# Expert outputs of a mixture-of-experts layer, added into sums in DRAM by accumulating indirect DMAs

### What does this kernel compute?

```python
h = tok(x, scharr)                                    # (8, 256, 256): gray image, two 3x3 filters, sum of magnitudes / 2
h = layernorm(h + long_convolution(h, ...))           # along each image's rows, by a kernel of 64 decays
xf = h.reshape(2048, 256)                             # one token per image row
gates = softmax(relu(xf @ Wr1 + br1) @ Wr2 + br2)     # 8 experts
tg, ti = top_k(gates, 2); tg = softmax(tg / 2)        # two experts for each token, and their weights
out = silu(xf @ Ws1 + bs1) @ Ws2 + bs2                # the shared expert, 256 -> 1024 -> 256
for e in range(8):
    he = silu(xf @ We1[e] + be1[e]) @ We2[e] + be2[e]
    out = out + sum(tg * (ti == e), -1)[:, None] * he
return layernorm(h + out)
```

### Which lines change?

The gate of each token is written behind its row in `rows_d` (256 values and two more: the first choice's gate, and what is added to it for the second), so that a gather brings it along, and VectorE multiplies the rows of y by it in their slot. `acc_d` in DRAM holds one sum for each token, started with the shared expert's output and h (units 0 to 4) or h alone, and the sends add to it. Unused rows of a slot go to rows behind the tokens'. Each send waits for the one before. In a slot GpSimd gathers ahead of its second low part, and copies the indices that VectorE copied before. The tail loads the 8 images' sums, one DMA each, and `mix` is gone from VectorE and GpSimd.

```diff
@@ sync
+            def start_sums(b):
+                rows = hln if b >= FIRST else acc
+                if b < FIRST:
+                    sp.wait_ge(s_y, b + 1)
+                sp.dma_start(of_image(acc_d, b), rows[:, 2 * b:2 * b + 2, :]).then_inc(s_start, 16)
+
             sp.wait_ge(s_pos, 1)
             load_w1(1, expert_of(0))
+            sp.wait_ge(s_gate_rows, 1)
+            sp.dma_start(rows_d[:, M:M + K_TOP].rearrange("(t p) k -> p t k", p=P), gate_rows[:]
+                         ).then_inc(keep["s_rows_d"], 16)
+            for b in range(FIRST, B):
+                start_sums(b)
             slot(0, 0)
+            for b in range(FIRST - 1):
+                start_sums(b)
             slot(1, 1)
+            start_sums(FIRST - 1)
...
-                for k in range(K_TOP):
-                    r0 = SLOTS * T + k * TOKENS + b * L
-                    sp.dma_start(rows[buffer][:, 2 * k:2 * k + 2, :],
-                                 ys_d[r0:r0 + L, :].rearrange("(j p) c -> p j c", p=P)).then_inc(s_rows[buffer], 16)
+            sp.wait_ge(s_sent, 32 * SLOTS)
+            for b in RETURN:
+                sp.dma_start(acc[:, 2 * b:2 * b + 2, :], of_image(acc_d, b)).then_inc(s_back[b], 16)
@@ gpsimd
-            def send(s, par):
-
-                for j in range(2):
-                    pool.indirect_dma_start(ys_d, bass.IndirectOffsetOnAxis(ap=place_now[:, par, j:j + 1].bitcast(U32), axis=0),
-                                            y[:, par, j, :], None).then_inc(s_sent[par], 16)
+            def send(par, j):
+
+                pool.indirect_dma_start(acc_d, bass.IndirectOffsetOnAxis(ap=place_now[:, par, j:j + 1].bitcast(U32), axis=0),
+                                        y[:, par, j, :], None, compute_op=ALU.add).then_inc(s_sent, 16)
...
-            def slot(s, par, ahead=True):
-                pool.wait_ge(s_y, FIRST + s - 1)
+            def slot(s, par, ahead=True, first=False):
                 if ahead:
                     pool.wait_ge(s_xt, s + 1)
+                    pool.wait_ge(s_gates, 2 * s + 2)
+                    pool.tensor_copy(source_now[:, par, :], sources[:, bass.ds(s + 2, 1), :]).then_inc(s_source_now, 1)
                     pool.wait_ge(s_source_now, s - 1)
+                if not first:
+                    pool.wait_ge(s_sent, 32 * s - 96)
+                pool.tensor_copy(place_now[:, par, :], places[:, bass.ds(s - 2, 1), :]).then_inc(s_place_now, 1)
+                pool.wait_ge(s_place_now, s - 1)
+                pool.wait_ge(s_y, FIRST + s - 1)
+                if first and par == 0:
+                    pool.wait_ge(s_start, 16 * B)
+                else:
+                    pool.wait_ge(s_sent, 32 * s - 64)
                 lo(FIRST + s, 1 - par, (0,))
-                send(s - 2, par)
-                lo(FIRST + s, 1 - par, (1,))
+                send(par, 0)
                 if ahead:
                     gather(s + 2, par, source_now[:, par, :])
+                pool.wait_ge(s_sent, 32 * s - 48)
+                lo(FIRST + s, 1 - par, (1,))
+                send(par, 1)
+
+            def last_send(s, par):
+                pool.wait_ge(s_sent, 32 * s - 32)
...
+                pool.wait_ge(s_y, FIRST + s + 1)
+                for j in range(2):
+                    pool.wait_ge(s_sent, 32 * s + 16 * j)
+                    send(par, j)
@@ vector
             def y_slot(s, par, first=False):
                 dve.wait_ge(s_g2, FIRST + s + 1)
                 if not first:
-                    dve.wait_ge(s_sent[par], 16 * s - 16 * par)
-                dve.tensor_copy(place_now[:, par, :], places[:, bass.ds(s, 1), :])
+                    dve.wait_ge(s_sent, 32 * s - 32)
                 e = dve.value_load(slot_e[0:1, bass.ds(s, 1)], min_val=0, max_val=E - 1)
                 dve.tensor_tensor(y[:, par], G2[1 - par].rearrange("p (j c) -> p j c", j=2),
-                                  b2_rows[:, bass.ds(e, 1), :].broadcast_to([P, 2, M]), ALU.add).then_inc(s_y, 1)
+                                  b2_rows[:, bass.ds(e, 1), :].broadcast_to([P, 2, M]), ALU.add).then_inc(s_summed, 1)
+                dve.wait_ge(s_summed, s + 1)
+                for j in range(2):
+                    ts = dve.tensor_scalar(y[:, par, j, :], y[:, par, j, :], gates[:, bass.ds(s, 1), j], None, ALU.mult)
+                ts.then_inc(s_y, 1)
...
+            def gate(s, par):
+
+                for j in range(2):
+                    dve.scalar_tensor_tensor(gates[:, bass.ds(s, 1), j], xs[:, par, j, M + 1:M + 2], second[:, bass.ds(s, 1), j],
+                                             xs[:, par, j, M:M + 1], ALU.mult, ALU.add).then_inc(s_gates, 1)
...
-            mix(0)
-            mix(1)
-            y_shared(LAST, FIRST, hln)
-            mix(2)
-            mix(3)
-            dve.wait_ge(s_mix, 4 * 4)
-            moments(*range(8))
+            for b in range(FIRST):
+                dve.wait_ge(s_back[b], 16)
+                moments(2 * b, 2 * b + 1)
+            dve.wait_ge(s_back[FIRST], 16)
+            y_shared(LAST, FIRST, acc)
+            dve.wait_ge(s_y, LAST + 1)
+            moments(10, 11)
             h1l(UNITS - 1, (UNITS - 1) % 2, (1, 3))
-            mix(4)
             scale(0)
-            mix(5)
...
```

More of the change, by code:

```diff
@@ L49 @@
 SLOT_TILES = SLOTS * T // P
-SMALL = EARLY + 2 * P + E * E + 1 + SLOT_TILES
+SMALL = EARLY + 2 * P + E * E + 2
 PARAMS = (("log_dt", MP), ("A_log", 1), ("taps", 18), ("seam_taps", 2), ("C_re", 2 * N_STATE))
@@ L77, in shape_constants @@
     small = np.concatenate([np.stack(bands + [row == col, ramp], 1).reshape(P, -1), seam.reshape(P, -1),
-                            1 - is_lo, is_lo, row < col, np.ones((P, P)), upto, pos,
-                            np.arange(SLOT_TILES) * P + pos], 1)
+                            1 - is_lo, is_lo, row < col, np.ones((P, P)), upto, pos, TOKENS + pos], 1)
     return np.ascontiguousarray(dft.reshape(P, -1), np.float32), np.ascontiguousarray(small, np.float32)
@@ L236, in _ @@
                 sp.wait_ge(s_ln, g + 1)
-                sp.dma_start(A["rows_d"][g * W2:(g + 1) * W2, :].rearrange("(t p) m -> p t m", p=P),
+                sp.dma_start(A["rows_d"][g * W2:(g + 1) * W2, 0:M].rearrange("(t p) m -> p t m", p=P),
                              hln[:, 4 * g:4 * g + 4, :]).then_inc(keep["s_rows_d"], 16)
@@ L692, in experts @@
     OWN = small[:, END:END + 1]
-    EMPTY = small[:, END + 1:]
+    TRASH = small[:, END + 1:END + 2]
     with ExitStack() as ctx:
@@ L707, in experts @@
         h1_hi, h1_lo = sb("h1_hi", [P, 2, IC, T], F32R), sb("h1_lo", [P, 2, IC, T], F32R)
-        xs, y = sb("xs", [P, 2, 2, M]), sb("y", [P, 2, 2, M])
+        xs, y = sb("xs", [P, 2, 2, M + K_TOP]), sb("y", [P, 2, 2, M])
+        second, gates = sb("second", [P, SLOTS, 2]), sb("gates", [P, SLOTS, 2])
+        gate_rows = sb("gate_rows", [P, TILES, K_TOP])
         places, sources = sb("places", [P, SLOTS, 2], I32), sb("sources", [P, SLOTS, 2], I32)
         place_now, source_now = sb("place_now", [P, 2, 2], I32), sb("source_now", [P, 2, 2], I32)
-        raw1_rows = raw1[:].rearrange("p c (r m) -> p c r m", m=M)
-        rows = [raw1_rows[:, 0], raw1_rows[:, 1], raw2[:, 0:4, :], raw2[:, 4:8, :],
-                xs[:].rearrange("p a j m -> p (a j) m")]
         acc = sb("acc", [P, TILES, M])
@@ L724, in experts @@
         col, col2 = rt("col", (P, TILES)), rt("col2", (P, TILES))
-        gate_w = rt("gate_w", (P, 2, TILES))
         rev = rt("rev", (P, E))
@@ L749, in experts @@
         s_in_tile, s_in_row, s_inverse = sem("s_in_tile"), sem("s_in_row"), sem("s_inverse")
-        s_source, s_source_now = sem("s_source"), sem("s_source_now")
+        s_source, s_source_now, s_place_now = sem("s_source"), sem("s_source_now"), sem("s_place_now")
         s_w1h, s_w1l, s_w2h, s_w2l = sem("s_w1h"), sem("s_w1l"), sem("s_w2h"), sem("s_w2l")
@@ L760, in experts @@
         s_y = sem("s_y2")
-        s_sent = [sem("s_sent0"), sem("s_sent1")]
-        s_rows = [sem(f"s_rows2_{i}") for i in range(len(rows))]
-        s_mix, s_mix2, s_weighed = sem("s_mix"), sem("s_mix2"), sem("s_weighed")
+        s_sent = sem("s_sent")
+        s_gate_rows, s_gates, s_start, s_summed = sem("s_gate_rows"), sem("s_gates"), sem("s_start"), sem("s_summed")
+        s_back = [sem(f"s_back{b}") for b in range(B)]
         s_done = sem("s_done")
@@ L771, in experts @@
         INVERSE = 256 + 2 * E
-        rows_d, ys_d = A["rows_d"], A["ys_d"]
-        BATCHES = ((0, 4), (4, 6), (6, 7), (7, 8))
+        rows_d, acc_d = A["rows_d"], A["acc_d"]
+        BATCHES = ((0, 5), (5, 6), (6, 7), (7, 8))
         ACT_BATCHES = 2
-        POOL_IMAGES = (6, 7)
         block = ctx.enter_context(nc.Block())
[L780 to L786, removed]
+        RETURN = (0, 1, 2, 3, 4, 5, 6, 7)
         @block.sync
@@ L807, in slot, with of_image @@
                 load_w2(s + 1, expert_of(s))
+            def of_image(table, b):
```

(96 more changed lines are left out.)

### Where does the old version spend its time?

One profiled execution on the slowest core, in us unless ns is written; L12 is line 12 of the kernel. 1 busy time (PEld: TensorE's weight loads), 2 busy tenths in 40 slices (PEclk: granted clock), 3 DMA queues, 4 the chain that ended last, 5 costly groups with the idle time before them and its releaser, 6 DMA issues.

```text
span 542.9 us, 10377 instructions
## 1 busy us (share of the span) xinstructions
PE 484.7 (89%) x3708; PEld 442.6 (82%) x3708; DVE 368.4 (68%) x489; ACT 314.8 (58%) x570; POOL 333.2 (61%) x220
## 2 busy tenths in 40 slices
PE   0888799886999999998999999999999989899953
PEld 0765456345999999998999999999999989899953
DVE  5736864715996348775767777777777767562895
ACT  6643222446754567764767666666666667576514
POOL 2012888700756744776878787788877768364930
PEclk9999999996999999998999999999999999899987
DMA  7325601120002157775465665666666676621724
GB/s 261 120 81 148 223 2 39 40 77 2 1 1 80 39 161 263 236 230 196 154 234 193 203 193 193 196 208 224 225 201 208 219 215 191 210 75 62 234 77 155
DMA packets 53999, 82.39 MB, mean 152 GB/s; under 512 B 3653, under 2 KB 44174, under 8 KB 53846
## 3 DMA queue, kind: packets, MB, share of 16 engines
q1 hardware_dynamic: 48320, 67.98, 39.0%
q0 software_dynamic: 4416, 12.06, 6.5%
q10 hardware_dynamic: 1238, 2.01, 1.0%
HBM read 71.42 MB, written 10.22 MB: 150 GB/s over the span
## 4 chain that ended last, share of the span: by engine, by line
PE 34%; POOL 14%; DVE 10%; DMA 10%; issue 6%; ACT 1%; DVEq 1%; POOLq 0%; ACTq 0%
PE psum L1063 20%; PE psum L1050 11%; DMA xs<-rows_d,source_now 10%; POOL xs L860 5%; POOL ys_d L854 5%; POOL h_lo L848 4%; DVE acc L1327 3%; DVE h_lo L1150 2%; PE psum L1076 1%; DVE stats L1313 1%; DVEq L1170 1%; DVE h_hi L1157 1%; PE psum L1094 1%; DVE w_lo L1140 1%; DVE w_lo L1213 0%
## 5 line engine op out<-in xcount | busy, mean ns | idle before, releaser
L848 POOL TENSOR_TENSOR h_lo<-scratch,h_hi 128x512 fp32r<-128x512 f32 x76 | 104.8, 1387 | 100.5 <-DVE h_hi L1157 60.5
L1063 PE MATMUL psum<-w_hi,h_hi 128*128 128x256 f32 x496 | 144.8, 292 | 6.6 <-DVE h_lo L1150 6.5
L1063 PE MATMUL psum<-w_lo,h_hi 128*128 128x256 f32 x496 | 142.6, 287 | 0.0
L1063 PE MATMUL psum<-w_hi,h_lo 128*128 128x256 f32 x496 | 142.4, 287 | 0.0
L951 ACT ACTIVATE scratch<-psum,b_now 128x256 f32<-128x256 f32 x184 | 74.6, 478 | 90.3 <-PE psum L1050 76.0
L1050 PE MATMUL psum<-x_hi,w_hi 128*128 128x256 f32 x496 | 101.1, 286 | 3.6 <-DVE w_lo L1213 3.0
L1063 PEld LDWEIGHTS psum<-w_hi,h_hi 128*128 128x128 f32 x496 | 97.4, 196 | 7.3 <-issue 7.0
L1050 PE MATMUL psum<-x_lo,w_hi 128*128 128x256 f32 x496 | 100.7, 285 | 0.0
L1050 PE MATMUL psum<-x_hi,w_lo 128*128 128x256 f32 x496 | 100.5, 284 | 0.0
L1063 PEld LDWEIGHTS psum<-w_lo,h_hi 128*128 128x128 f32 x496 | 97.5, 197 | 0.0
L1063 PEld LDWEIGHTS psum<-w_hi,h_lo 128*128 128x128 f32 x496 | 97.4, 196 | 0.0
(11 more groups left out here) (175 smaller groups left out, 637.9 us busy)
## 6 DMA issues: line engine op xcount, KB each, us to landing
raw<-in_W_dram SPq DMA_DIRECT2D x50, 1024.0 KB, 5.9
image<-in_x_dram SPq DMA_DIRECT2D x8, 768.0 KB, 5.8
raw<-ys_d SPq DMA_DIRECT2D x14, 256.0 KB, 3.1
rows_d<-hrow SPq DMA_DIRECT2D x4, 512.0 KB, 2.9
b_rows<-in_b_dram ACTq DMA_DIRECT2D x1, 1152.0 KB
out_dram<-acc SPq DMA_DIRECT2D x1, 1024.0 KB, 4.2
ys_d<-y,place_now POOLq DMA_INDIRECT x46
xs<-rows_d,source_now POOLq DMA_INDIRECT x38, 6.7
```

The source lines that it names most:

```text
L848: pool.tensor_tensor(h1_lo[:, par, 2 * j:2 * j + 2, :], h1[:, 2 * j:2 * j + 2, :], h1_hi[:, par, 2 * j:2 * j + 2, :].bitcast(F32), ALU.sub ...
L1063: mm = pe.matmul(RB[:, 0:M] if last and j else G2[par][:, j * M:(j + 1) * M], h[:, par, ic, j * P:(j + 1) * P], w[:, wpar, ic, :], start=( ...
```

### How fast was the old version?

| what | before |
|---|---|
| median of three runs | 543.61 us |
| profiled execution: its time, its span | 544.7 us, 542.9 us |
| TensorE busy, granted clock over the span | 484.7 us (89%), 0.97 |
| VectorE, ScalarE, GpSimd busy | 368.4, 314.8, 333.2 us |
| chain that ended last, largest shares | TensorE 34%, GpSimd 14%, VectorE 10%, DMA 10% |
| sends of y (GpSimd, 46) | 78.0 us, mean 1696 ns |
| gathers of x in the loop (GpSimd, 38) | 72.2 us, mean 1901 ns |
| low parts on GpSimd (76) | 104.8 us, mean 1387 ns |

### Did it help?

The edit cost 2.4% of the run time.

The changed kernel takes 557.1 us in the median of four executions (552.67 to 562.82), beside 542.18 us before: 1.0238 times as long, 95% interval 1.0191 to 1.0286. Run once more later beside other executions of the kernel before it took 550.84 us (549.51 to 561.24), 1.0152 times as long (1.0116 to 1.0189). The ratios are taken over the faster executions, so they are not the quotients of these medians. The kernel is slower by 1.5 to 2.4%, and it varies more; its longer executions have the lower granted clock (0.953 at 562.82 us, 0.965 at 552.67). The profiled execution, the shortest of its four, has a span of 550.8 us against 542.9.

The account below looks back on a forecast made before the run. The prediction took GpSimd's slot, lengthened by waits for landing sends, to bound the loop. From 543.6 us, 28 us more in the loop and 9 us less in the tail gave about 562 us, range 532 to 590.

Parts of the forecast that it names:

- GpSimd is the engine to watch: Slot loop: GpSimd's slot lasts 12.60 us with only 1.71 us idle, and the change puts waits into its work.
- slower by more than 1%: Whole kernel: the outcome held likeliest, chance 0.60, against 0.11 for within 1% and 0.29 for faster by over 1%.
- The loop was to cost 1.4 us a slot: Slot loop: GpSimd's slot grows to about 14.0 us; some 20 slots at 1.4 us more cost 28 us.
- the wait behind the second send: GpSimd's slot: only the old idle time covers the second send's landing; about 3.5 us of waiting a slot.
- the landing of an adding send: GpSimd's sends: estimated at 3 to 4 us, against about 2.6 us after issue for a plain send.
- Moving the gathers forward can return only TensorE's short stalls: Slot loop: TensorE is already busy nearly throughout, so earlier gathers return little; no separate size given.
- The tail was to give 8 to 10 us: Tail: half the bytes come back and 9.00 us of weighted sums go, against serial last sends; 8 to 10 us off.
- The strongest way to the other side: Loop: landings about 2.5 us, issues 1.0 us, slots no longer; tail gain alone, 532 us; faster by over 1% had 0.29.

### Why was the prediction right in its sum and wrong in both its terms?

The main cause is shown by four kernels that differ in two things only: whether a send waits for the landing of the one before, and whether it adds or writes. (Those with two tables load one of them in the tail and leave out half of the experts' rows, and those that write have no sums. They price the sends and are no finished kernels.)

| | sends add | sends write |
|---|---|---|
| each waits for the one before | 1.0152 of before, 13.22 and 13.28 us a slot | 0.999, 12.86 us |
| two tables, no such wait | 0.9975, 13.07 us | 0.9561, 12.06 us |

The changed kernel is slower because its sends load GpSimd twice: each adding issue takes 1.63 us instead of 1.06, and each send stands behind the landing of the one before, 43.0 us of waits in one execution. In the loop's part of the chain that ended last, landings of sends have 30.3%; before, nothing in the loop waited for one. Either load alone takes the slot past TensorE's pace of 12.06 us, where the rest of the change would have brought it, and gives back the rest's whole gain: 541.8 us with the waits alone, 540.56 us with the adding alone (beside 541.67 us before), 520.06 us with neither (beside 543.56). With neither, TensorE is busy nearly without a pause in the loop, 119.30 of 120 us. The loads don't simply add up, since GpSimd's waits hide time in which it would have contended with VectorE: with adding sends, h_lo, its low parts of the hidden rows, grew from 1550 to 2029 ns when the waits were taken away, and the loop was hardly shorter. Of the 10 us that this gave back, 7.5 us lie in the tail.

- "GpSimd is the engine to watch", and slower by more than 1%: right. The forecast was 562 us, and 557.1 was measured at first, 550.84 later. But the sum hides two errors against each other, and that it came so near the first median is luck: in the traces the change costs 7 to 8 us, where the forecast had 19.
- The loop was to cost 1.4 us a slot, 28 us in all. The traces show 0.35 to 0.41 us a slot, 7 to 8 us, and part of that goes over TensorE's clock (10.2 and 6.8 us at 1.2 GHz in the loop, 3.4 us before). The mis-sized term is the wait behind the second send, 3.5 us with 0.5 us of copies on top; GpSimd stood idle there for 1.7 us in the median. A landing takes 4.3 us from the start of its issue, so 2.7 us from the issue's end, and the copies run during it: about 1.5 to 1.8 us of idle time are left in most slots, no more than GpSimd's idle time before (35.7 us ahead of the loop's h_lo before, 36.4 after). And the gathers, at their new place, took 1.39 us each instead of 1.90, 1.0 us a slot.
- The forecast put only the landing of an adding send above a plain one's. The runs showed the reverse: landings alike after the issue, and the issue 0.57 us longer, two in a slot. No term stood for that.
- "Moving the gathers forward can return only TensorE's short stalls" was wrong in size. With neither load the loop runs at 12.06 us instead of 12.87, 15 us over 19 slots: TensorE waited for gathers over and over before, 15.3 us in 16 waits, and 1.6 us in 5 with neither load. In the changed kernel it waited 20.0 us in 15. The gain was there, and the sends took it.
- The tail was to give 8 to 10 us and gave 0.4 to 1.6 in the traces. Loading half the bytes and leaving out `mix`, the weighted sums, did help: from the second product of the first shared unit behind the slots to the end it is 32.9 us, where before it was 40.6, and a wait of TensorE of 6.5 us for VectorE's low parts is gone. But that product itself waited 7.32 us for low parts behind the last slot's serial sends on GpSimd, a wait that the forecast didn't follow. With the low parts moved ahead of these sends the wait is gone from the trace and the tail 5 us shorter; in the times this stays unproven.
- The strongest way to the other side was landings of about 2.5 us and issues of 1.0 us, with the slots as short as before or at TensorE's own pace, 532 us. The landings came near it with 2.7 us after the issue's end, the adding issues didn't with 1.63 us. Even with sends that write and wait (issue 1.06 us, landing 2.8 us behind it) the kernel took 541.8 us. TensorE's own pace came only with both the waits and the adding taken away, at 520.06 us.

What stays open: the spans of the two traces are 7 to 8 us longer than before, the median of the first four executions is 15 us above before, and no long execution was traced. What the second table's loads in the tail would add to the kernels with two tables wasn't measured.

### What carries over to other kernels?

Here accumulating DMAs bought a tail with half the loads at the price of an order: the kernel lets sends to the same sums go one at a time, and each costs its issuing engine a longer issue. They didn't even move fewer bytes in all, 82.44 MB against 82.39, since the sums have to be started. Count what the issuing engine has left in the period before its work is lengthened. A second table takes off the waits, but with adding sends the kernel was only as fast as before, even without the second table's loads; what gained, 520.06 us, was the rest of the change with sends that neither wait nor add. Such sends the kernel before has, each row with a place of its own; they and the gathers at their new place were not measured in one complete kernel. An instruction that others need doesn't belong behind a send that waits, above all in the tail, where nothing covers it. And when an engine's waits are taken away, look for what they hid: here, with adding sends, contention with VectorE.

### What did the hardware show that was not expected?

- An accumulating indirect DMA of 128 rows of 1 KB shows 128 packets of 1 KB where a plain one shows 32 of 4 KB, beside 16 small ones each, and an issue of 1.63 us on GpSimd against 1.06. In the kernels whose sends wait for each other it lands as soon after its issue as a plain one (2.7 and 2.8 us).
- GpSimd's issues of indirect DMAs are stretched by VectorE's `tensor_tensor` with both inputs in SBUF. In the kernel with neither load a plain issue took 3.02 us while VectorE formed a low part of the weights (from 391.13 us, 2.29 us long), and 1.01 us a little earlier. Of this kernel's 46 sends, the 23 that overlap such an instruction by over 0.3 us took 2.86 us in the median, the other 23 took 1.01:

```profile
387.42 1.01 POOL L853 DMA_INDIRECT acc_d<-y,place_now  x1 [0.17 <-issue]
...
391.27 3.02 POOL L853 DMA_INDIRECT acc_d<-y,place_now  x1 [0.16 <-issue]
```

The Trainium skill, "SBUF — State Buffer", section "Who interferes with whom", takes it, as an inference, that such a VectorE instruction leaves descriptor generation alone; for the issue as a whole this measurement differs, and it decides. An indirect issue also takes its indices from a tile, here `place_now`; which part of the issue is held up isn't shown.
